# First convolution fed from a second, pixel-major copy of its input

### Which function is being tuned?

```python
x = x + _L0_conv_ref(_gn(x), w_large, gamma_large, beta_large, w_small, gamma_small, beta_small)

def _L0_conv_ref(x, w_large, gamma_large, beta_large, w_small, gamma_small, beta_small):
    out = _dw_conv_bn(x, w_large, gamma_large, beta_large)          # 31 x 31 taps, one filter per channel
    return out + _dw_conv_bn(x, w_small, gamma_small, beta_small)   # 5 x 5 taps

def _dw_conv_bn(x, w, gamma, beta):     # x: 16 images, 192 channels, 56 x 56 pixels
    y = depthwise_conv(x, w)
    mean, var = jnp.mean(y, axis=(0, 2, 3)), jnp.var(y, axis=(0, 2, 3))   # of a channel over images and pixels
    return (y - mean) * rsqrt(var + EPS) * gamma + beta

def _gn(v, G=32, eps=1e-05):            # 32 groups of 6 channels, one mean and variance for each group and image
    return (v - m) / jnp.sqrt(s + eps)
```

### What was edited?

`conv_block(...)` for the first layer is replaced by `first_block(...)`. The host layout gives the input a second time, as `x_pixels`, with the 112 pixels of two image rows on partitions, and the kernel loads both copies of each group. The GroupNorm mean and variance are still computed from the first copy; a matmul of ones with two diagonal matrices spreads scale and shift of the 96 image-channels over 112 partitions, and VectorE applies them there to the second copy. The low part is computed on GpSimd. The BatchNorm statistics are taken from the kept convolution results with pixels on partitions, and an averaging matrix over those partitions replaces the one over images. The two results are scaled and added in place, the sum is turned back once, and the input is added as VectorE reads it from PSUM. `gamma`, `beta` and the filter maxima are loaded broadcast over 128 partitions. The accumulators in PSUM are two for each filter. `Norm` takes the number of partitions as an argument. The core of the diff:

```diff
-            BACK = [slot(0.15 + 0.13 * k) for k in range(2 * nb)]
-            INTO = [slot(3.0 + 0.15 * b) for b in range(nb)]
-            AVG_IN, AVG_BN, AVG_OUT = [slot(0.55), slot(0.75)], [slot(2.25), slot(2.5)], [slot(5.5), slot(5.7)]
...
-            BACK = [slot(0.15 + 0.2 * k) for k in range(2 * nb)]
-            INTO = [slot(4.1 + 0.2 * b) for b in range(nb)]
+        AVG_BN, AVG_IN, AVG_OUT = [slot(0.4), slot(0.6)], [slot(2.2), slot(2.35)], [slot(5.3), slot(5.5)]
+        BACK = [slot(x) for x in (1.75, 1.95, 2.5, 2.7, 3.3, 3.7, 4.0)]
+        SPREAD = slot(2.75)
+        HI = [slot(3.6), slot(3.8)]
...
             def load_x(g, m):
-                met(res_used, g - XS + 2)
+                met(out_done, nb * (g - XS + 1) + 1)
                 met(x_in, 16 * g)
...
+                pool.dma_start(xg[:, m, :], rows_of(srcg, extra(g))).then_inc(x_in, 16)
+            def load_pixels(g, p):
+                met(xp_used, HALVES * (g - 1))
+                met(xp_in, 16 * g)
+                pool.dma_start(xp[:, p].rearrange("q i c -> q (i c)"), pixels[bass.ds(extra(g), 1)].rearrange("o q i -> (o q) i")).then_inc(xp_in, 16)
             def load_factors(g, p):
...
+                met(combined, 2 * GC * (g - 1) + 1)
+                met(coef_in, 32 * g)
+                for tile, tensor, n in ((gb, bn_in, 4), (kmax, kmax_in, 2)):
+                    at = tensor[bass.ds(g * GC, 1), 0:1, 0:1]
+                    pool.dma_start(tile[:, p], bass.AP(at.tensor, at.offset, [[0, OUT], [B * n, GC], [1, n]])).then_inc(coef_in, 16)
+            def extra(g):
+                return g if isinstance(g, int) and g < GROUPS else g % GROUPS
+            def split_lo(g, p, h):
+                pool.wait_ge(hi_done, HALVES * g + h + 1)
+                nc.gpsimd.tensor_tensor(half(lo[:, p], h), half(xn[:], h), half(hi[:, p], h), ALU.subtract).then_inc(lo_done, 1)
             def stage(g, p, m, finish, prepare):
+                load_factors(g, p)
                 if prepare:
...
+                    load_pixels(g + 2, p)
+                    for h in range(HALVES):
+                        split_lo(g + 1, 1 - p, h)
+                    load_x(g + 2, (m + 2) % XS)
...
-                wait(pe, evac[j], g * GC + c)
+                wait(pe, evac[j], g * GC + c - 1)
...
-            def turn_in(g, b):
+            def spread_scale(g):
+                pe.wait_ge(small.sem, 2 * (g + 1))
+                wait(pe, xn_done, HALVES * g)
+                mm(RS[0:RPX, 0:2 * GP], ones[:], diag[:].rearrange("c v x -> c (v x)"), start=True, stop=True).then_inc(spread_done, 1)
+            def turn_back(g, p, b):
                 if b == 0:
...
+                    pe.wait_ge(combined, 2 * GC * (g + 1) + 1)
+                pe.wait_ge(out_done, nb * g + max(b - 1, 0) + 1)
                 for i in range(per):
...
-                    last = nc.tensor.transpose(FT[b % 2][0:RPX, i * GP:(i + 1) * GP], xr[:, j * RPX:(j + 1) * RPX], ident[0:GP, 0:GP])
-                last.then_inc(turned, 1)
-            def turn_back(g, p, k):
...
-                    last = nc.tensor.transpose(BT[k % 2][0:GP, i * OUT:(i + 1) * OUT], conv[j][:, p, b * per + i, :], ident[:])
+                    last = nc.tensor.transpose(BT[b % 2][0:GP, i * OUT:(i + 1) * OUT], conv[0][:, p, b * per + i, :], ident[:])
                 last.then_inc(back, 1)
...
-            def split_hi(g, p, b):
...
+                    wait(act, back, nb * (g - 1) + 1)
+                if c == 0 and j == 1:
+                    wait(act, combined, 2 * GC * (g - 1) + 1)
+                nc.scalar.activation(conv[j][:, p, :, c * B:(c + 1) * B], CV[j][c % 2][:, 0:N].rearrange("p (r b) -> p r b", b=B), ACT.Copy).then_inc(evac[j], 1)
+            def split_hi(g, p, h):
+                act.wait_ge(xn_done, HALVES * g + h + 1)
+                if h == 0:
                     wait(act, conv_done[1], GC * (g - 1))
...
-                nc.scalar.activation(rows[:, ::-1, :], FT[b % 2][0:RPX, 0:per * GP].rearrange("p (r c) -> p r c", c=GP), ACT.Copy).then_inc(hi_done, 1)
...
-            def copy_back(g, k):
...
+                nc.scalar.activation(half(hi[:, p], h), half(xn[:], h), ACT.Copy).then_inc(hi_done, 1)
...
-            def normalise(g, p, m):
...
-                v.tensor_scalar(xr[:, ::-1], xg[:, m, :], scale, shift_, ALU.mult, ALU.add).then_inc(x_used, 1)
-            def split_lo(g, p):
...
-                    v.tensor_tensor(lo[:, p, rows, :][:, ::-1, :], FT[b % 2][0:RPX, 0:per * GP].rearrange("p (r c) -> p r c", c=GP),
...
-            def y_stats(g, p):
+                statistics(bn6, mv, xg[:, m, :], x_bn_done, n_in, g)
+            def diagonals(g):
+                n_in.dve_rstd(dve, g)
+                small.turn(g)
+                wait(dve, spread_done, g)
+                small.step(dve, v.scalar_tensor_tensor(nbias[:], n_in.mg[:], -1.0, n_in.r[:], ALU.mult, ALU.mult))
+                v.tensor_scalar(diag[:, 0, :], ident[0:GP, 0:GP], n_in.r[:], None, ALU.mult)
+                small.n += 1
+                v.tensor_scalar(diag[:, 1, :], ident[0:GP, 0:GP], nbias[:], None, ALU.mult).then_inc(small.sem, 1)
+            def normalise(g, p):
+                dve.wait_ge(xp_in, 16 * (g + 1))
+                dve.wait_ge(spread_done, g + 1)
+                for h in range(HALVES):
+                    wait(dve, lo_done, HALVES * (g - 1) + h + 2)
+                    factor = RS[0:RPX, 0:GP].unsqueeze(1).to_broadcast([RPX, HR, GP])
+                    v.tensor_tensor(half(xn[:], h), half(xp[:, p], h), factor, ALU.mult).then_inc(xp_used, 1)
+                for h in range(HALVES):
+                    dve.wait_ge(xp_used, HALVES * g + h + 1)
+                    term = RS[0:RPX, GP:2 * GP].unsqueeze(1).to_broadcast([RPX, HR, GP])
+                    v.tensor_tensor(half(xn[:], h), half(xn[:], h), term, ALU.add).then_inc(xn_done, 1)
+            def channel_stats(g, c, p):
+                if c == 0:
+                    wait(dve, n_bn.ready, g + 1)
                 for j in range(2):
...
-                        last = v.bn_stats(y6[:, j, b, :], y[j][:, b * BW:(b + 1) * BW])
+                    dve.wait_ge(evac[j], g * GC + c + 1)
+                    last = v.bn_stats(y6[:, c, j, :], conv[j][:, p, :, c * B:(c + 1) * B])
                 last.then_inc(y_bn_done, 1)
...
+                dve.wait_ge(y_bn_done, g * GC + c + 1)
                 dve.sem_inc(spare, 1)
                 for j in range(2):
...
+                    last = v.bn_aggr(ymv[:, c, j, :], y6[:, c, j, :])
+                if c == GC - 1:
+                    last.then_inc(n_bn.stats, 1)
             def bn_factors(g, p):
                 n_bn.dve_rstd(dve, g)
...
+                r, mg = (x[:].rearrange("q (c j) -> q c j", j=2) for x in (n_bn.r, n_bn.mg))
+                fin.step(dve, v.tensor_tensor(fac[:], r, gb[:, p, :, 0:2], ALU.mult))
                 fin.step(dve, v.tensor_tensor(fac[:], fac[:], kmax[:, p], ALU.mult))
...
-            def finish_out(g, p, m):
...
+                fin.step(dve, v.tensor_tensor(cst[:], mg, fac[:], ALU.mult))
+                fin.step(dve, v.tensor_tensor(cst[:], gb[:, p, :, 2:4], cst[:], ALU.subtract))
+                fin.step(dve, v.tensor_tensor(shift[:], cst[:, :, 0], cst[:, :, 1], ALU.add))
+            def channel(j, p, c):
+                return conv[j][:, p, :, c * B:(c + 1) * B]
+            def combine(g, p):
+                for c in range(GC):
+                    v.tensor_scalar(channel(0, p, c), channel(0, p, c), fac[:, c, 0:1], shift[:, c:c + 1], ALU.mult, ALU.add).then_inc(combined, 1)
+                for c in range(GC):
+                    dve.wait_ge(combined, 2 * GC * g + c + 2)
+                    v.scalar_tensor_tensor(channel(0, p, c), channel(1, p, c), fac[:, c, 1:2], channel(0, p, c), ALU.mult, ALU.add).then_inc(combined, 1)
+            def residual(g, m, b):
+                dve.wait_ge(back, nb * g + b + 2)
+                if b == 0:
                     dve.wait_ge(stored, 16 * g + 16)
-                    fin.step(dve, v.tensor_scalar(out[:], y[0][:], fa, shift[:], ALU.mult, ALU.add))
-                    fin.step(dve, v.tensor_tensor(out[:], out[:], xg[:, m, :], ALU.add))
...
+                rows = slice(b * BW, (b + 1) * BW)
+                pairs = BT[b % 2][0:GP, 0:per * OUT].rearrange("p (i x) -> p i x", x=OUT)
+                turned = bass.AP(pairs.tensor, pairs.offset, [list(pairs.ap[0]), [OUT, per], [PITCH, 2], [1, W]])
+                to, x = (tile.rearrange("p (i r x) -> p i r x", r=2, x=W) for tile in (out[:, rows], xg[:, m, rows]))
+                v.tensor_tensor(to, turned, x, ALU.add).then_inc(out_done, 1)
...
+            def batch_norm(g, p):
+                fin.turn(g)
+                dve.wait_ge(coef_in, 32 * (g + 1))
+                fin.step(dve, v.tensor_tensor(kmax2[:], kmax[:, p], kmax[:, p], ALU.mult))
+                means, variances = (ymv[:, :, :, k].rearrange("q c j -> q (c j)") for k in range(2))
```

(35 more changed lines are left out.)

### Where does the old version spend its time?

One profiled execution on the slowest core, in us unless ns is written; L12 is line 12 of the kernel. 1 busy time (PEld: TensorE's weight loads), 2 busy tenths in 40 slices (PEclk: granted clock), 3 DMA queues, 4 the chain that ended last, 5 costly groups with the idle time before them and its releaser, 6 DMA issues. The chain is left out here.

```text
span 9075.9 us, 125715 instructions
## 1 busy us (share of the span) xinstructions
PE 7850.2 (86%) x35705; PEld 4747.4 (52%) x35705; DVE 6761.0 (74%) x8478; ACT 4378.2 (48%) x9386; POOL 5327.5 (59%) x2575
## 2 busy tenths in 40 slices
PE   6999999999677775888888888888888888869999
PEld 4666666666566552444444444444444444435555
DVE  3555555555488886899999999999999999953333
ACT  1222222222577773666666666666666666632221
POOL 0000000000488886788888888888887887866665
PEclk9999999999899996999999999999999999989999
DMA  5666566665233332233333333333333333336665
GB/s 140 148 150 157 144 150 150 154 148 140 66 102 96 96 102 80 79 94 85 86 92 88 84 88 92 86 86 94 85 84 95 87 84 94 85 97 158 163 162 147
DMA packets 371441, 1001.89 MB, mean 110 GB/s; under 512 B 84909, under 2 KB 238469, under 8 KB 348165
## 3 DMA queue, kind: packets, MB, share of 16 engines
q1 hardware_dynamic: 333574, 823.55, 35.8%
q10 hardware_dynamic: 31519, 131.36, 5.5%
q0 software_dynamic: 5632, 38.62, 1.8%
HBM read 819.89 MB, written 209.30 MB: 113 GB/s over the span
## 5 line engine op out<-in xcount | busy, mean ns | idle before, releaser
L1684 POOL TENSOR_TENSOR l_hc<-l_h,l_crep 128x1176 f32<-128x1176 f32 x1024 | 2534.0, 2478 | 796.8 <-DVE l_h L1723 481.4
L1492 PE MATMUL l_psum_y<-l_hc,l_ident 128*128 128x392 f32 x6168 | 2278.6, 515 | 85.8 <-DVE l_y L1734 83.5
L446 PE MATMUL l_psum_conv<-l_hi,l_toep 112*128 112x432 f16 (+8 forms) x7680 | 1997.2, 328 | 4.7 <-issue 3.6
L1492 PEld LDWEIGHTS l_psum_y<-l_hc,l_ident 128*128 128x128 f32 x6168 | 1214.1, 200 | 976.3 <-issue 128.2
L1723 DVE TENSOR_TENSOR_SCAN l_h<-l_decay,l_psum_dub 128x1179 f32<-128x1179 f32 x576 | 1502.8, 2609 | 53.5
L1588 ACT ACTIVATE l_decay<-l_delta,l_aneg 128x392 f32<-128x392 f32 x2313 | 1310.1, 610 | 1.2 <-POOL l_delta L1640 0.5
L446 PE MATMUL l_psum_conv<-l_lo,l_toep 112*128 112x432 f16 (+8 forms) x3840 | 1259.6, 328 | 0.0
L402 POOL DMA_DIRECT2D l_x<-in_x x32 | 16.5, 516 | 1978.9 <-DVEq L661 1924.5
L1707 DVE TENSOR_TENSOR l_psum_dub<-l_du,l_psum_b 128x1179 f32<-128x1179 f32 x768 | 1067.0, 1389 | 79.4 <-ACT l_du L1575 45.7
L951 POOL TENSOR_TENSOR l_acc<-l_acc,l_prod 96x1568 f32<-96x1568 f32 x256 | 900.1, 3518 | 198.3 <-ACT l_prod L1067 184.4
L446 PEld LDWEIGHTS l_psum_conv<-l_hi,l_toep 112*128 112x128 f16 x7680 | 760.2, 99 | 469.1 <-issue 8.4
(11 more groups left out here) (246 smaller groups left out, 12779.6 us busy)
## 6 DMA issues: line engine op xcount, KB each, us to landing
l_toep<-taps_l SPq DMA_DIRECT2D x384, 645.8 KB
l_crep<-bc_seq SPq DMA_DIRECT2D x1028, 196.0 KB, 3.6
l_toep<-copies SPq DMA_DIRECT2D x384, 154.0 KB
l_brep<-bc_seq SPq DMA_DIRECT2D x514, 98.0 KB, 3.1
l_x<-x ACTq DMA_DIRECT2D x33, 1344.0 KB, 14.4
x<-l_xo SPq DMA_DIRECT2D x130, 336.0 KB, 4.1
out_dram<-l_out ACTq DMA_DIRECT2D x32, 1260.0 KB, 7.7
l_x<-x SPq DMA_DIRECT2D x132, 294.0 KB, 7.6
```

What stands on the lines that cost most here:

```text
L446: last = mm(CV[j][:, i0 * B:(i0 + n) * B], rows_[:, r * PITCH:r * PITCH + OUT], img[:, p, i0 + d:i0 + d + n, c * B:(c + 1) * B], start=(d ...
L1492: last = mm(Yb[k][:, 0:TS], ident[:], hc[:, n % RING, k, :], start=(n == 0), stop=(n == NST - 1))
L1684: nc.gpsimd.tensor_tensor(hc[:, n % RING], h[:, n % 4, :, 1:TE], crep[:, q % CRING, n % CN, :].unsqueeze(1).to_broadcast([128, ND, TS]), A ...
```

### How fast was the old version?

| quantity | before |
| --- | --- |
| time, median of 3 executions | 9085.39 us (9085.08 to 9086.38) |
| profiled execution, its own time | 9077.63 us |
| span of the profiled execution | 9075.9 us |
| mean granted TensorE clock, share of full speed | 0.949 |
| TensorE matmuls busy over the span | 7850.2 us (86%) |
| VectorE busy over the span | 6761.0 us (74%) |
| first convolution matmul of the first convolution | at 74.78 us |
| bytes moved by DMA over the span | 1001.89 MB |

### Did it help?

Change in run time: -1.4%.

The kernel after takes 8952.79 us (median of 4 executions, 8950.75 to 8953.91); the kernel before took 9085.24 us beside it. The ratio is 0.9855, 95% interval 0.9838 to 0.9872: 132.5 us or 1.5% faster. A stretch runs from the start of its first to the start of its last TensorE matmul.

A forecast was written before the change was run, and what follows sets the result against it. TensorE was taken to bound the first convolution: 5.1 us less per group, about 158 us over 31 steady groups, and 8 us less at the stage's end gave 8920 us, range 8885 to 8990.

The forecast's parts named there:

- What bounds the stage: First convolution: TensorE sets the time, busy 69.00 of 69.00 us per group, so what leaves its queue shortens the stage.
- The main cause and its size: First convolution, TensorE's queue: fewer transposes save 2.4 and 3.1 us, one added matmul costs 0.4; 5.1 us per group.
- VectorE and DMA: First convolution: VectorE takes 35 to 42 us per group, DMA share rises to some 0.8, still hidden by three buffers.
- the strongest way to a slower kernel: First convolution: early transpose slots or late filters make TensorE wait over 7 us per group, ending near 9150 us; slower 0.06.
- Start and end of the stage: First convolution: priming the first group costs the same within 3 us; the bare end, 33 us before, takes 8 us less.

### Why was the prediction right, and what its sum left out?

**What bounds the stage: right.** The prediction said that TensorE alone sets the time of the first convolution. It was busy for the whole of a group before (69.00 of 69.00 us) and after (63.36 of 63.36 us). With 28 transposes per group put back on TensorE, as many and as large as the removed input transposes and doing nothing for the result, the stage grew by 74.0 us, from 2052.9 to 2126.9 us, while VectorE's work stayed the same. With one PSUM accumulator for each filter as before, the kernel took 8955.85 us instead of 8952.79 us: that part of the change brings nothing that shows.

**The main cause and its size: right.** The prediction took 7 fours of input transposes at 0.34 us and 7 fours of output transposes at 0.44 us out of each group and added 0.4 us for the spread matmul, 5.1 us per group and 158 us over 31. The steady group fell from 68.40 to 63.36 us, 5.04 us, and the stretch of the first convolution from 2206.6 to 2052.9 us, 153.7 us; the spread matmul takes 0.33 us. The kernel became faster because 56 of 84 transposes per group left the queue of an engine that never rests there. For the 28 input transposes an experiment shows it (74.0 us over 31 groups, 2.3 us each); for the 28 output transposes it rests on the 0.44 us that four of them take and on the sum coming out.

**VectorE and DMA: right.** Forecast were 35 to 42 us per group for VectorE and a DMA share of 0.8; measured 39.12 us and 0.79, both hidden. The new fixed slots, named as the strongest way to a slower kernel, held TensorE for 1.1 us in the whole stage.

**Start and end of the stage: nearly right.** The end was to win 8 us and won 6.1 us (61.1 to 55.0); the start was to stay within 3 us and lost 3.1 us. At the start VectorE now scales on pixels in 6.0 us, and ScalarE and GpSimd split in halves behind it (2.79 and 5.41 us) before the first matmul.

**What the sum left out: 31.6 us in stages that the diff doesn't touch.** The prediction stopped at the end of the changed stage; forecast were 8920 us, measured 8952.79 us. Its range up to 8990 us had room for that, but none of its terms stands for it: that the time fell inside owes something to the width. The spectral layer grew by 3.2, the scan layer by 10.5 and the last convolution by 17.9 us. The cause is where their loops stand in the engines' instruction streams; by count, places that differ by a multiple of 256 instructions gave the same time. The changed stage has fewer TensorE instructions and others on VectorE, ScalarE and GpSimd, so all code behind it moved. In the last convolution TensorE ran a few matmuls behind each of the four loop ends, stood 2.0 to 2.8 us each time without waiting for a semaphore (9.8 us in all, 0.8 us before), and then ran for some us at 1.2 GHz (granted clock 0.57 in the 7 us behind one such gap, 1.00 in the 12 us ahead of the loop end). Idle instructions that put this loop back to its old place took the stage from 966.9 to 948.2 us; idle instructions that put it to the new place in the kernel before took it from 949.0 to 965.7 us; and with all later loops at their old places on all engines the three stages were within 0.4 us of their old times. The scan layer's loss isn't TensorE's: with the 28 extra transposes, which move TensorE's loops alone, it still took 4445.4 us; which of the other engines it comes from stays open. The spectral layer's 3.2 us stand against 2 us between two profiles of one code. That the stop itself is a wait for instructions is read from the trace: in all twelve such stops of three kernels TensorE resumed 1.3 to 1.6 us after the end of a 16,384-byte packet on an instruction queue. The Trainium skill's page "Runtime: NRT & Kernel Launch", section "Instruction fetch mechanics", says that a taken branch whose target isn't loaded stalls the engine until the fetch is done; the measured stages agree that a loop end costs, and show that how much depends on the loop's place and that the stop can come some matmuls behind the jump.

**What stays open.** The first convolution has such loop ends too. Before, its four loop ends lengthened a group by 4.2, 6.4, 7.7 and 5.3 us, partly in a wait for ScalarE's copies; after, by 7.5, 8.5, 2.4 and 8.6 us; with its loop moved from place 247 to place 149 (the number of its first instruction in TensorE's stream, modulo 256) by 8.9 to 9.3 us. Place doesn't decide everything there. With idle instructions added only behind this stage, so with the same code at the same place, the four loop ends cost 7.6, 8.3, 8.7 and 8.6 us and the stage took 2058.4 us instead of 2052.9 us. The third loop end differs in when an instruction packet came: at 2.4 us it started 1.6 us ahead of the last matmul of the pass (1295.13 against 1296.70), at 8.7 us it started 3.0 us behind it (1298.65 against 1295.69). What sets that moment wasn't found. In the profile after, the loop ends took 3 us off the saving of the steady groups (31 x 5.04 = 156 us). Moving the loop from 247 to 149 did not help: 2061.9 us, 3.5 to 9.0 us more than the two profiles at 247.

### What carries over to other kernels?

Where one engine is busy for the whole of a stage, price a change by the distance between instruction starts on that engine, times the count; that gave 5.1 us per group where 5.04 came. Then look at the stages behind it: a change of instruction counts moves every later loop in the instruction stream, and a loop end cost 4 to 5 us more on TensorE for that alone (17.9 us for 4), so compare the stretches of unchanged stages before a difference is put down to the change. A few idle instructions can move such a loop, but on TensorE they cost 0.15 us each as soon as they outlast the engine's wait, and that wait was shorter than its idle time between two stages: about 10 us. Two profiles of the same code in the first convolution differed by 5.5 us, so a difference of a few us in such a stage needs more than one profile.

### What did the runs show that was not expected?

- Behind a gap of 0.99 us, five matmuls and a gap of 2.77 us the granted clock was 0.57 on average in the next 7 us, where it had been 1.00; with the second gap gone (0.54 us at the jump alone) it stayed at 1.00 and the matmuls 0.18 us apart.
- Idle semaphore increments start 0.15 us apart on TensorE (158 in 24 us). Ahead of the last convolution 158 of them lengthened the step by 14.0 us and 98 by 4.9 us: both times about 10 us lay in the wait, less than TensorE's idle time there suggests.
- The in-place passes over one channel cost more per element than the old ones: VectorE's scale and shift of 128x448 values in runs of 16 takes 508 ns on average, 1.13 ns a column, against 1.90 us for 96x3136 in one run, 0.61 ns a column. The two differ in length and in layout, and no run separates the two. VectorE was busy for 39.12 of 63.36 us, so it cost nothing here.
